# A decoder layer: five rows of the last cross group normalised on ScalarE instead of VectorE

## What was changed

In the last group, rows 0 to 4 are normalised by ScalarE as `xs * rstd + shift`, in passes 2 to 6; the shift, minus mean times rstd, is made by GpSimd in the same pass. VectorE keeps rows 5 to 7. On VectorE the split of the second half of the values stands in pass 1 instead of 2, and the rebuilds of the first two FFN weights at the end of passes 5 and 6 instead of the end of 4 and the start of 7. The counts of two semaphores at the end of the kernel move by 5.

```diff
@@ -1436,6 +1436,11 @@
                     if b != 1 and len(at) > 1 and ORDER[at[1][1]][1] in KEPT:
                         keep(*at[1])
 
+            def row_normal(b):
+                act.wait_ge(last_shift_ready, b + 1)
+                act.activation(xs[:, b, :], xs[:, b, :], ACT.Identity, bias=shift[:, b:b + 1],
+                               scale=rstd[:, b:b + 1]).then_inc(ln_done, 1)
+
             def last_group():
                 g = NG - 1
                 for b in range(NB):
@@ -1445,6 +1450,8 @@
                     probs_round(s, b)
                     if b < 7:
                         exps(A_UNITS + s + 1, (b + 1) % 4)
+                    if 2 <= b < 7:
+                        row_normal(b - 2)
                     if b == 0:
                         for e in range(3):
                             wd_round(g, e, False)
@@ -1639,12 +1646,12 @@
                    .then_inc(total_ready, 1)
 
             def row_squares(b):
-                act.wait_ge(mean_ready, b + 1)
+                act.wait_ge(mean_ready, 5 + b + 1)
                 act.activation(wf[:, b, DM:2 * DM], xs[:, b, :], ACT.Square, bias=total[:, b:b + 1],
                                accum_out=squares[:, b:b + 1]).then_inc(squares_ready, 1)
 
             def row_scaled(b):
-                act.wait_ge(last_shift_ready, b + 1)
+                act.wait_ge(last_shift_ready, 5 + b + 1)
                 act.activation(xs[:, b, :], xs[:, b, :], ACT.Identity, bias=shift[:, b:b + 1],
                                scale=rstd[:, b:b + 1]).then_inc(act_ln, 1)
 
@@ -1711,6 +1718,14 @@
                 pool.wait_ge(varep_done, n + 1)
                 pool.tensor_tensor(rstd[:, b:b + count], varep[:, b:b + count],
                                    cpow.to_broadcast([P, count]), ALU.pow).then_inc(rstd_ready, 1)
+
+            def shift_of(b):
+
+                pool.tensor_scalar(total[:, b:b + 1], moments[:, b, 0:1], -1.0, None, ALU.mult).then_inc(mean_ready, 1)
+                pool.wait_ge(mean_ready, b + 1)
+                pool.wait_ge(rstd_ready, NB + b + 1)
+                pool.tensor_tensor(shift[:, b:b + 1], total[:, b:b + 1], rstd[:, b:b + 1], ALU.mult)\
+                    .then_inc(last_shift_ready, 1)
 
             def co_subtract(n):
                 pool.wait_ge(co_in, 32 * (n + 1))
@@ -1869,6 +1884,8 @@
                         normalise(A_UNITS + s + 1, (b + 1) % 4)
                     if b >= 2:
                         deviation(NB + b - 2, b - 2)
+                    if 2 <= b < 7:
+                        shift_of(b - 2)
                     if b in (2, 3, 5):
                         difference(0, {2: 0, 3: 1, 5: 2}[b])
 
@@ -1935,7 +1952,7 @@
                 if b >= 3:
                     pool.tensor_scalar(total[:, b:b + 1], moments[:, b, 0:1], -1.0, None, ALU.mult)\
                         .then_inc(mean_ready, 1)
-                pool.wait_ge(mean_ready, b + 1)
+                pool.wait_ge(mean_ready, 5 + b + 1)
                 pool.tensor_tensor(shift[:, b:b + 1], total[:, b:b + 1], rstd[:, b:b + 1], ALU.mult)\
                     .then_inc(last_shift_ready, 1)
 
@@ -2372,7 +2389,6 @@
                         for e in range(3):
                             wd_rest(g, e)
                     if b == 7:
-                        rebuild(0, 1)
                         x2_rest(0)
                         x2_rest(1)
                     add_before(g, b)
@@ -2389,7 +2405,7 @@
                         dve.wait_ge(co_sum, NCO)
                         dve.tensor_reduce(csum3[:, 0:3], csum[:, :, :].rearrange("p n m -> p m n"), AXX,
                                           ALU.add).then_inc(cototal_ready, 1)
-                    if b == 2:
+                    if b == 1:
                         v_rest(g, 1)
                     if b == 3:
                         dve.wait_ge(cototal_ready, 2)
@@ -2398,10 +2414,11 @@
                     if b == 7:
                         x2_rest(2)
                         x2_rest(3)
-                    if b >= 2:
+                    if b == 7:
+                        dve.wait_ge(ln_done, LN0 + NB + 5)
                         layer_norm(NB + b - 2, b - 2, b - 2)
-                    if b == 4:
-                        rebuild(0, 0)
+                    if b in (5, 6):
+                        rebuild(0, b - 5)
 
             layer_norm(NB - 1, NB - 1, 0)
             for b in range(4, 7):
```

## What the kernel has to compute

```python
x = _layernorm(x + _L0_attn_ref(x, w_qkv, w_o))                      # 32 heads of 16, 8 kv heads, causal
x = _layernorm(x + _L0_xattn_ref(x, ctx, ctx, Wq, Wk, Wv, Wd))       # 32 heads of 128, 8 kv heads, causal
x = _layernorm(x + _L0_ffn_ref(x, w1, mean_w1, w2, mean_w2, w3, mean_w3))

def _layernorm(x, axis=-1, eps=1e-05):
    m = jnp.mean(x, axis=axis, keepdims=True)
    v = jnp.var(x, axis=axis, keepdims=True)
    return (x - m) / jnp.sqrt(v + eps)

def _binary_diff_weight(w, base):                                    # for each of the three FFN weights
    d = w - base
    coeff = jnp.mean(jnp.abs(d))
    return base + coeff * jnp.sign(d)
```

## Where the time went without the edit

| what | value |
|---|---|
| time, median of 3 | 942.05 us (941.14 to 942.99) |
| time of the profiled execution | 943.03 us |
| its span | 941.2 us |
| TensorE busy | 914.5 us (97%) |
| VectorE busy | 620.5 us (66%) |
| ScalarE busy | 555.5 us (59%) |
| GpSimd busy | 524.3 us (56%) |
| 675 to 722 us: weight load of TensorE waited for pT_l of VectorE | 1.9 us in total, 2 times |
| 675 to 722 us: ScalarE waited for TensorE before aT_h | 6.7 us in total, 6 times |
| rebuild of one weight on VectorE (wf, 128x1024), median | 1.276 us |
| normalisation of a row on VectorE (xs, 128x512), median | 0.536 us |

### Profiler output for the unedited kernel

How to read it: one execution, slowest core, us unless ns; L and a number is a source line. 1 busy time by engine, 2 the same in 40 slices (tenths; PEclk the granted TensorE clock), 3 DMA queues, 4 the chain that set the end, 5 groups by cost and what they waited for, 6 DMA issues and landing times.

```text
span 941.2 us, 15937 instructions
## 1 busy us (share of the span) xinstructions
PE 914.5 (97%) x4668; PEld 750.3 (80%) x4668; DVE 620.5 (66%) x2135; ACT 555.5 (59%) x1678; POOL 524.3 (56%) x501
## 2 busy tenths in 40 slices
PE   9999999998999999999999999999999999999996
PEld 6777777766788878888888888888877888888885
DVE  4655666666447565657556575674888888677657
ACT  4239888888545655655646555575556445555535
POOL 1526666645167465555556546554256498877513
PEclk9999999999999999999999999999999999999998
DMA  7596666653132232422424234142322233321102
GB/s 253 168 246 161 152 148 139 152 129 124 40 101 62 85 119 84 146 85 62 148 71 130 85 83 147 52 146 62 119 89 91 89 134 135 129 95 46 46 0 90
DMA packets 95669, 104.53 MB, mean 111 GB/s; under 512 B 6497, under 2 KB 70113, under 8 KB 94561
## 3 DMA queue, kind: packets, MB, share of 16 engines
q1 hardware_dynamic: 95424, 103.26, 37.7%
q10 hardware_dynamic: 160, 0.26, 0.1%
HBM read 90.92 MB, written 12.58 MB: 110 GB/s over the span
## 4 chain that ended last, share of the span: by engine, by line
PE 74%; DVE 7%; issue 5%; ACT 5%; POOL 4%; DMA 3%; SPq 1%; POOLq 0%; DVEq 0%; ACTq 0%
PE bank L654 14%; PE bank L656 14%; PE bank L655 14%; PE bank L926 5%; PE bank L988 4%; PE bank L987 4%; PE bank L985 4%; PE bank L1146 3%; PE bank L1144 3%; PE bank L1145 3%; ACT prob L1260 3%; POOL prob L1669 2%; PE bank L936 2%; PE bank L809 2%; PE bank L824 2%
## 5 line engine op out<-in xcount | busy, mean ns | idle before, releaser
L1669 POOL TENSOR_TENSOR prob<-prob,rinv 128x512 f32<-128x512 f32 x128 | 140.5, 1098 | 251.3 <-DVE rinv L2057 251.1
L1260 ACT ACTIVATE prob<-prob,nmax 128x128 f32<-128x128 f32 x512 | 198.5, 396 | 24.0 <-DVE nmax L2049 24.0
L2049 DVE CUSTOM_DVE_ANT_0 prob<-bank,consts 128x128 f32<-128x128 f32 x512 | 117.5, 285 | 51.1 <-issue 49.7
L654 PE MATMUL bank<-wd_h,aT_h 128*128 128x512 f32 x256 | 101.0, 395 | 4.1 <-DVE aT_l L2215 3.5
L1260 ACT ACTIVATION_READ_ACCUMULATOR prob<-prob,nmax 128x1 f32 x512 | 99.9, 195 | 0.0
L656 PE MATMUL bank<-wd_h,aT_l 128*128 128x512 f32 x256 | 99.7, 389 | 0.0
L655 PE MATMUL bank<-wd_l,aT_h 128*128 128x512 f32 x256 | 99.7, 389 | 0.0
L2222 DVE TENSOR_TENSOR xs<-bank,xs 128x512 f32<-128x512 f32 x64 | 44.0, 688 | 84.2 <-PE bank L656 84.1
L1346 ACT ACTIVATE aT_h<-bank 128x512 fp32r<-128x512 f32 x64 | 38.1, 595 | 85.5 <-PE bank L656 83.5
L2215 DVE TENSOR_TENSOR aT_l<-bank,aT_h 128x512 fp32r<-128x512 f32 x64 | 44.0, 688 | 41.3 <-ACT aT_h L1346 39.2
L926 PE MATMUL bank<-kT,qc 128*128 128x128 f32 x512 | 67.4, 275 | 0.0
(11 more groups left out here) (221 smaller groups left out, 2635.1 us busy)
## 6 DMA issues: line engine op xcount, KB each, us to landing
cw<-fw_dram SPq DMA_DIRECT2D x56, 192.0 KB, 2.8
cm<-fm_dram SPq DMA_DIRECT2D x56, 192.0 KB, 3.0
fw<-fw_dram SPq DMA_DIRECT2D x21, 512.0 KB, 4.0
fm<-fm_dram SPq DMA_DIRECT2D x21, 512.0 KB, 4.9
qS<-q_scratch SPq DMA_DIRECT2D x32, 256.0 KB, 4.8
wd_r<-wd_dram SPq DMA_DIRECT2D x32, 256.0 KB, 5.2
wraw<-wq_dram SPq DMA_DIRECT2D x12, 512.0 KB, 4.9
v_scratch<-v_st SPq DMA_DIRECT2D x16, 256.0 KB, 3.2
```

The source lines that it names most:

```text
L654: pe.matmul(out, lh, rh, start=first, stop=False)
L1260: a = act.activation(prob[:, i, e, :], prob[:, i, e, :], ACT.Exp, bias=nmax[:, i, e:e + 1], scale=-1.0, accum_out=rsum[:, i, e:e + 1])
L1669: pool.tensor_tensor(prob[:, i], prob[:, i], bcast(rinv[:, i, :], P, True), ALU.mult)\
L2049: m = dve.tensor_tensor_reduce(prob[:, i, e, :], score_bank[:, bass.ts(e, P)], cmask, -scale, 3.4e38, ALU.add, ALU.min, nmax[:, i, e:e + 1])
```

## A guess before measuring

The prediction took a ring between engines to bound the last cross group's passes, and TensorE the rest. Pass 2 2.2 us later, four passes 6.9 more, pass 7 0.4 back: 8.7 us slower, 950.7 us, range 947.5 to 953.

## Timing with the edit

New time over old: 1.0092, so slower.

The changed kernel takes 951.38 us (median, 951.04 to 951.83) beside 942.52 us before on the same chip. The ratio is 1.0092, 95% interval 1.0077 to 1.0106: it is 8.9 us slower. The profiled execution took 951.04 us, with a span of 949.2 us.

What follows compares the result with a forecast made beforehand.

Steps and rivals of the forecast that it cites:

- A pass of 7.25 us: Last cross group, passes 2 to 6: exponentials to aT_h 3.0, aT_h to next exponentials 2.59, exponentials 1.65 us.
- Pass 2 later by 2.2 us: Last cross group: pass 2's aT_h comes 2.2 us later, 0.1 of it from the v split now ahead of it.
- Four passes, 6.9 us: Passes 2 to 6, aT_h to aT_h: four passes of 7.25 take 29.0 us against 22.1, 6.9 more.
- Pass 7 gives back 0.4 us: Pass 7 of the last cross group: VectorE loses a weight rebuild there, which gives back 0.4 us.
- The sum: Whole kernel: 2.2 later in pass 2, 6.9 more in four passes, 0.4 back in pass 7, 8.7 us slower.
- The other side of the forecast: Last cross group: shift ready before ScalarE wants it, stalls and 0.4 vanish, kernel 940.0 us; chance of faster 0.03.
- two stalls of TensorE: In two passes TensorE waits for pT_l behind VectorE's v split or wf rebuild, some 0.8 us each.

## Review

### Why the prediction was right

The main cause: the passes of the last group are a ring between the engines. In it ScalarE makes the exponentials and then aT_h, the rounded high part of the attended rows, and the mask on VectorE that follows aT_h leads to the next exponentials. The change puts a row's normalisation between the exponentials and aT_h, and there ScalarE waits for a shift that GpSimd makes behind the probabilities, which it can't begin before those exponentials are done. With GpSimd making rstd and shift ahead of the probabilities, and nothing else changed, the kernel took 941.54 us instead of 951.38, beside 942.27 before. With the wait alone, the rows back on VectorE, it took 948.52: 6.25 us of the loss are the wait, and the other 2.9 us are the row, which stands behind the wait and so in the ring.

- **A pass of 7.25 us, from one aT_h to the next.** It measured 7.30 us, four times over. Its parts were forecast from rows of the kernel before, and the sum came closer than they did, since two misses partly cancelled. The row on ScalarE was taken as 0.5 us, from aT_h's 0.6 less the overlap; it holds the next instruction up for 0.72 us (its own duration 0.81, start to start 685.31 - 684.59). GpSimd's rstd to shift was taken as 1.14 us from the tail of the kernel and measured 1.04, and the handover of the shift, taken as 0.07 us, measured 0.04. The handover to GpSimd, 0.29 us, and aT_h to exponentials, 2.56 for 2.59 us, came as read. The row's size agrees with the Trainium skill, *ScalarE: Activation LUTs*, section "What ACT_TABLE_LOAD costs", which gives 186 ns + 0.833 ns an element for immediate operands, about 93 ns more for each operand that is a column of pointers, and an overlap of about 93 ns between instructions back to back: this row has two such operands, bias and scale, and an estimate by it is 0.80 us, with 0.71 to the next instruction.
- **Pass 2 later by 2.2 us.** From aT_h of pass 1 to that of pass 2 it took 7.43 us (677.88 to 685.31) for 5.29 before (678.67 to 683.96), 2.14 more. The forecast had 0.1 us in it for VectorE's split of the second half of the values, now one pass earlier, and that was wrong: in its new slot the split took 0.69 us, not 1.37 as before, and delayed nothing.
- **Four passes, 6.9 us.** 29.20 against 22.11 us, 7.09 more.
- **Pass 7 gives back 0.4 us, as VectorE loses a rebuild there.** The size came, and by luck: the reason was wrong. From aT_h of pass 6 to aT_l of pass 7 it took 5.84 us (714.51 to 720.35) for 6.31 us (706.07 to 712.38), 0.47 less. But the rebuild stands ahead of aT_l in that stretch in both kernels, only a few instructions earlier. With VectorE's slots moved and the rows left on it the stretch took 6.31 us, nothing less; with the wait alone, slots moved and rows on VectorE too, 6.30. What the changed kernel lacks there is the normalisation of a row, which held VectorE's next instruction up for 0.45 us (707.61 to 708.06 before).
- **The sum.** 2.14 + 7.09 - 0.47 = 8.76 us in the trace, 8.7 forecast and 951.38 - 942.52 = 8.86 measured. From aT_l of pass 7 to the end of the span it is 228.8 us in both kernels: the rest, which TensorE bounds, made none of it up.
- **The other side of the forecast, 940.0 us if the shift came early.** With GpSimd's shift ahead of the probabilities it was 941.54 us, ratio 0.9992, interval 0.9983 to 1.0002. The forecast took it that two stalls of TensorE, of 0.8 us each, would vanish. The one behind the value split did (5.12 us for 5.95). The one behind the first rebuild moved from the step between passes 4 and 5 to the one between 5 and 6, where it cost 0.35 us in this kernel, by way of a shift that GpSimd made late under it, and 1.43 us where ScalarE's row was put behind pT_h of the next pass instead (5.51 and 6.59 us against 5.16). The trace of the kernel at 941.54 us has 1.65 us less than before from aT_h of pass 1 to aT_l of pass 7, where 2.0 were forecast; the medians differ by 0.73 us only, and what makes up the difference is not shown.
- **What was not forecast and did not matter.** In the changed kernel the granted clock was 0.50 from 687.6 to 691.0 us, the lower level of 1.2 GHz, and matmuls of 128x512 came 0.43 us apart for 0.23 at 2.4 GHz. Before it fell, TensorE had stood idle for 2.27 us, waiting for aT_l, and before the second fall (mean 0.53 from 701.3 to 704.9 us) for 2.29. The passes with the fall took 7.30 us as those without, because a ring that waited for GpSimd had room: the residual add and the statistics behind the slow product still ended 0.49 us ahead of aT_h's end. With the wait alone TensorE's idle stretches there were 1.6 us at most, the clock was 1.00 over every step, and 6.25 us of the loss were there; the rest is accounted for by the row. The two spacings agree with the Trainium skill, *TensorE: Matmul & The Clock Gate*, section "What's actually happening", which has the gate pass either half of the pulses or all of them.

### What to carry to other kernels

Work moved to an engine with idle time is free only where its inputs are ready in that idle time. Ask what the producer waits for: here GpSimd made the shift behind an instruction that waited for the very exponentials ScalarE had just done, and so two engines' independent work became one chain. Look first at the order on the producer: making each shift ahead of the instruction that waits took back 951.38 - 941.54 = 9.8 us, with no work changed. The gain over the kernel before was still not shown (941.54 beside 942.27 us, interval of the ratio 0.9983 to 1.0002). And before counting on work that moves between two slots of an engine, look whether it leaves the stretch that is waited for: the second rebuild moved from one pass to another and gave nothing back (6.31 us for 6.31).

### What the runs showed of the hardware

Instructions of VectorE and GpSimd took longer in rows where both engines worked on tiles of SBUF at the same time. VectorE's split of the values, in the kernel before:

```profile
686.43 1.37 DVE L1977 TENSOR_TENSOR vg_l<-v_r,vg_h 128x512 fp32r<-128x512 f32 x1
```

It took 1.37 us where GpSimd's subtraction of 2.39 us ran until 687.25, and 0.69 us in the changed kernel, where GpSimd stood idle. In the kernel with ScalarE's row behind pT_h of the next pass the rebuild took 2.45 us with such a subtraction under way, and 1.28 elsewhere. GpSimd's rstd, on a single column, took 1.55 us instead of 0.55 under a rebuild. The Trainium skill, *SBUF — State Buffer*, section "Who interferes with whom", says that a VectorE instruction with two SBUF inputs contends with a GpSimd instruction that reads SBUF, and these rows agree, as all of these instructions of VectorE have two. So does pT_l, which reads one operand from PSUM (`bank`): wholly inside a subtraction (685.24 us, subtraction from 684.17 to 686.58) it took 0.69 us, no more than elsewhere. Two inputs are not the only case, though: VectorE's normalisation of a row reads one tile and two columns, and with only its slots moved it took 1.13 us instead of 0.54 where it began (703.92) within a subtraction that ended at 704.77.

The slow rebuild began 1.37 us before the subtraction ended (700.64 and 702.01) and ended 1.08 us after it (703.09), so it can have done little in the first part. No run here took the GpSimd instruction away alone, so the cause of this side effect is read from rows that stand together, and not shown by an experiment.
